# Two accumulating matmuls of an output projection in two neighbouring slots of TensorE instead of one

**Trace summary.** How to read it: one execution, slowest core, us unless ns; L and a number is a source line. 1 busy time by engine, 2 the same in 40 slices (tenths; PEclk the granted TensorE clock), 3 DMA queues, 4 the chain that set the end, 5 groups by cost and what they waited for, 6 DMA issues and landing times. The chain is left out here.

```text
span 1556.2 us, 47455 instructions
## 1 busy us (share of the span) xinstructions
PE 1282.0 (82%) x19488; PEld 738.5 (47%) x19488; DVE 805.9 (52%) x1772; ACT 904.1 (58%) x1692; POOL 685.6 (44%) x1405
## 2 busy tenths in 40 slices
PE   2584988898988777599999998899986688988885
PEld 1531554454545442355555554244433455555553
DVE  4253656565656537355555554712276355555543
ACT  0162555565546557377777776743375477777763
POOL 0004666565656420566666662011201566666630
PEclk9996999999999999799999999999998799999986
DMA  2502534353434400544444440000000654544423
GB/s 68 154 16 55 103 64 94 73 96 71 98 69 79 88 2 0 91 87 88 89 89 89 87 84 9 1 0 0 0 1 12 110 95 90 92 90 89 90 45 109
DMA packets 136906, 103.79 MB, mean 67 GB/s; under 512 B 14681, under 2 KB 136434, under 8 KB 136690
## 3 DMA queue, kind: packets, MB, share of 16 engines
q1 hardware_dynamic: 136690, 100.75, 33.2%
HBM read 9.08 MB, written 4.19 MB: 9 GB/s over the span
## 5 line engine op out<-in xcount | busy, mean ns | idle before, releaser
L555 DVE TENSOR_REDUCE negmax<-ps_nat 128x8 f32<-128x616 f32 (+1 forms) x384 | 361.2, 940 | 419.0 <-PE ps_nat L456 256.9
L644 ACT ACTIVATE p<-ps_st 128x1024 f32<-128x1024 f32 (+1 forms) x256 | 260.8, 1019 | 147.8 <-PE ps_st L490 147.7
L507 PE MATMUL ps_po<-p,vz 77*32 77x128 f32 (+1 forms) x6144 | 253.0, 283 | 26.6 <-issue 24.6
L456 PE MATMUL ps_nat<-stacks 64*128 64x77 bf16 (+1 forms) x3072 | 134.8, 209 | 76.2 <-DMA stacks<-parts 72.5
L507 PEld LDWEIGHTS ps_po<-p,vz 77*32 77x32 f32 (+1 forms) x6144 | 148.0, 110 | 65.2 <-issue 31.2
L673 POOL CAST nm<-negmax 128x32 bf16<-128x32 f32 x192 | 40.1, 209 | 314.4 <-DVE negmax L555 314.4
L483 PE MATMUL ps_st<-stacks 64*77 64x128 bf16 (+1 forms) x3072 | 158.3, 223 | 24.5 <-ACT p L644 22.1
L644 ACT ACTIVATE p<-ps_st,key_bias 77x1024 f32<-77x1024 f32 x128 | 141.5, 1105 | 59.8 <-PE ps_st L490 59.7
L687 POOL TENSOR_TENSOR ot<-vv,den 128x256 f32<-128x256 f32 x192 | 139.6, 727 | 73.5 <-ACT den L636 72.2
L456 PEld LDWEIGHTS ps_nat<-stacks 64*128 64x128 bf16 x3072 | 78.9, 97 | 176.1 <-issue 152.5
L699 POOL TENSOR_TENSOR whole<-whole,parts 128x512 f32<-128x512 f32 x96 | 98.3, 1024 | 137.1 <-ACT parts L607 137.1
(11 more groups left out here) (142 smaller groups left out, 2105.8 us busy)
## 6 DMA issues: line engine op xcount, KB each, us to landing
stacks<-parts SPq DMA_DIRECT2D x512, 128.0 KB, 3.3
stacks<-parts SPq DMA_DIRECT2D x256, 77.0 KB, 2.6
p<-in_x_dram SPq DMA_DIRECT2D x16, 256.0 KB
out_dram<-p SPq DMA_DIRECT2D x16, 256.0 KB, 2.4
p<-in_ctx_dram SPq DMA_DIRECT2D x16, 154.0 KB
ht<-in_L_xcond_adaLN_W_dram SPq DMA_DIRECT2D x1, 576.0 KB
w<-in_L_xcond_mlp_W_dram SPq DMA_DIRECT2D x2, 256.0 KB
wqkv<-in_L_xcond_qkv_W_dram SPq DMA_DIRECT2D x1, 192.0 KB
```

Of the source, the lines that this page charges most:

```text
L456: m = t.matmul(c.ps_nat[h][:, nk * g:nk * g + nk], qst[half(h), par, at, S * j:S * j + S], kst[half(h), par, at, nk * j:nk * j + nk], star ...
L507: m = t.matmul(bank[32 * g:32 * g + 32, S * p:S * p + S], c.vz[0:nk, i % 2, j, g, 32 * hh:32 * hh + 32], c.p[0:nk, hh, S * g:S * g + S], s ...
L555: v.tensor_reduce(c.negmax[:, step % 2, 8 * p:8 * p + 8].rearrange("p (h g) -> p h g", h=2), c.nat_pair[:].rearrange("p (h n) -> p h n", h ...
L644: a.activation(c.p[0:nk, 2 * p:2 * p + 2, :].rearrange("p h n -> p (h n)"), c.st_pair[0:nk, :], ACT.Exp, bias=bias).then_inc(exped, 1)
```

**Starting point.**

| | us |
|---|---|
| median of 3 runs (lowest to highest) | 1558.55 (1547.29 to 1561.41) |
| the profiled execution | 1558.07 |
| its span in the trace | 1556.2 |
| busy: PE, PEld | 1282.0 (82%), 738.5 (47%) |
| busy: ACT, DVE, POOL | 904.1 (58%), 805.9 (52%), 685.6 (44%) |
| output projections, PE L415, 192 instructions, mean 716 ns | 112.6 |
| mean granted TensorE clock over the span | 0.936 |

**Reference program.**

```python
def _attn(q, k, v, mask):                       # 16 heads of 8
    s = jnp.einsum('bqhd,bkhd->bhqk', q, k) * scale
    s = jnp.where(mask, s, jnp.finfo(s.dtype).min)
    return jnp.einsum('bhqk,bkhd->bqhd', jax.nn.softmax(s, axis=-1), v)

self_out = _attn(q, k, v, attn_mask).reshape(b, s, d) @ attn_out_W
x = x + g_msa * self_out                        # L0: self attention, 128 keys
cross = _attn(qc, kc, vc, cond_mask).reshape(b, s, d) @ co_W
x = x + g_x * cross                             # L0: cross attention, 77 keys
x = x + g_mlp * mlp_out                         # L0: MLP
return x_q + (out @ Wp + bp)                    # L1: cross attention, 77 keys
```

**Change tried.** The first product of the output projection stays in slot 5. The second one becomes a job of its own, "o2", that stands at the end of slot 6, behind values. The bank is handed to DVE behind the second product, so DVE reads it in slot 7 instead of slot 6; the loops of all engines run one iteration longer.

```diff
-    LAST = max(slot_jobs) + 2
+    LAST = max(slot_jobs) + 3
...
             def project(job):
                 kind, i = job
+                if kind == "o2":
+                    bank = pj(("o", i))
+                    t.matmul(bank[:], wo[:, 1, :], c.ot[:, i % 2, 1, :], start=False, stop=True).then_inc(pj_full, 1)
+                    return
...
                 if kind == "o":
                     pe.wait_ge(out_ready, G * i + G)
-                    for p in range(2):
-                        m = t.matmul(bank[:], wo[:, p, :], c.ot[:, i % 2, p, :], start=p == 0, stop=p == 1)
+                    t.matmul(bank[:], wo[:, 0, :], c.ot[:, i % 2, 0, :], start=True, stop=False)
+                    return
...
                 if u in slot_jobs:
                     project(slot_jobs[u])
+                if u - 1 in slot_jobs and slot_jobs[u - 1][0] == "o":
+                    project(("o2", slot_jobs[u - 1][1]))
...
+            ready_at = {u + (2 if job[0] == "o" else 1): job for u, job in slot_jobs.items()}
             for u in range(FIRST, LAST):
-                if rotate and u - 1 in slot_jobs:
-                    read(slot_jobs[u - 1])
+                if rotate and u in ready_at:
+                    read(ready_at[u])
...
-                if not rotate and u - 1 in slot_jobs:
-                    read(slot_jobs[u - 1])
+                if not rotate and u in ready_at:
+                    read(ready_at[u])
```

**Estimate beforehand.** PE's work between natural(8i) and the next unit's DVE maximum was taken to set the self attention's turn. Gains of 16, 6 and 1.5 us, total 23.5, from 1558.07 gave about 1534.5 us; range 1523 to 1554.

**After the run.** Faster: a run takes 1.4% less time than it did.

The changed kernel takes **1533.65 us** (median of 4 runs, 1529.72 to 1535.93) against 1558.52 before: ratio 0.9855, 95% interval 0.9822 to 0.9888. In a later set of runs of the same two (e11) it was 1532.11 against 1558.62, ratio 0.982 (0.9792 to 0.9848). The forecast was 1534.5. The profiled execution took 1535.93, its span 1534.1.

The account below looks back on a forecast made before the run.

Parts of the forecast that it names:

- D: Rival, chance 0.11: self attention's DMA wait falls to about 1.3, half-clock stretches get rarer, 9 us more gained: 1525.6.
- B: Rival, chance 0.14: longer slot 7 delays ACT's split, SP waits amid its 16 DMA issues, 10 us given back: 1544.6.
- The loop: Self attention: work between natural(8i) and the DVE maximum behind natural(8i+1) sets the 26.18 us turn; gain 16 us.
- (b): Measured part of a self attention turn: from DVE's maximum of unit 8i+1 to the first DMA issue; 4.78 us before.
- (a): Measured part of a self attention turn: from DVE's maximum of unit 8i to that of 8i+1; 5.02 us before.
- C: Rival, chance 0.12: the DMAs do not follow, their wait gains what slot 5 loses; only 7.5 us remain: 1550.6.
- Half a projection, 0.86 at full clock: Self attention, slot 5: moving the second product out saves PE 0.86 us a turn, all of which comes through.
- Half clock, nine turns at 1.5: Self attention: nine slow groups at 1.2 GHz each gain 1.5 us in slot 5, bounds 0.9 and 2.0.
- Slot 7, 0.45: Self attention: DVE's add, maximum, shuffle and copy make slot 8 start some 0.45 us later than by PE alone.
- (c): Measured part of a self attention turn: from the first DMA issue to the next maximum of a unit 8i; 16.52 us before.
- Third phase, 6 us: Third attention phase: slot 5 gains about 0.8, slot 6 loses 0.4; 0.4 us in 15 groups, bounds 0 and 12.
- Second phase, a gain of 1.5: Second attention phase: slot 5 shortens by 0.86, slot 6 hides only 0.1; 0.1 x 15 groups, bounds 0 and 5.

Follow-up runs that it names:

- e11: The change once more, in a later set of runs, against the kernel before: 1532.11 us against 1558.62, ratio 0.982.
- e7: Kernel before, with the whole projection of the self attention moved to slot 4, ahead of the DMA wait: 1531.83 us, ratio 0.9831.
- e4: Whole projection moved from slot 5 to slot 6 in all three phases: 1578.81 us, ratio 1.0135 against the kernel before.
- e10: Kernel before, plus one unread product ahead of natural(8i) in the self attention: 1545.42 us against 1558.62, ratio 0.9892.
- e6: Changed kernel, plus one unread product ahead of natural(8i) in the self attention: 1530.24 us, ratio 0.9831 against the kernel before.
- e3: Kernel before, with only DVE's add moved from slot 6 to slot 7, both products staying in slot 5: 1550.43 us, ratio 0.9956.

**Why the prediction was right.**

The time, the direction and the phase that carries it came as forecast, and so did most of its signs: the DMA waits stay (13, at 1.2 us), ACT's 0.74 in the third phase is gone, the second phase kept its length within 0.8 us and its clock of 1.00. From natural(8i) to the maximum behind natural(8i+1) it is 3.48 us at full clock where 3.3 was forecast, and 4.8 in most slow turns where 4.6 was. But two of the signs of being wrong were there too: a granted clock of 0.98 in the self attention (D), and SP waiting for the second L707 (B), at a small price. That the total came within 1 us is luck: its terms missed by up to 7 us, in both directions. By its steps:

*The loop.* Confirmed. (b) stays at 4.8 us whatever is moved, e7 and e4 move the same work out of (a) and differ by where it lands, and C, that the DMAs don't follow, is refuted.

*Half a projection, 0.86 at full clock, and the add, 0.25.* Together 1.1; measured 4.0 to 3.0 in (a), and 3.97 to 3.03 between e10 and e6: 0.94. The add is 0.3 (e3), so PE's half is worth 0.65 by difference, which is also what PE's starts say (1.82-1.15 = 0.67). The step "what could be late next is the exponential" named the wrong one: it is DVE's copy, and 0.2 us stay with it. I had not put the copy of slot 5 beside PE's new time.

*Half clock, nine turns at 1.5.* This is the term that was mis-sized most. A slow turn became 1.2 shorter (5.6 to 4.4), not 1.5, but four to five of eight slow turns are no longer slow. I had the wait's fall from 1.87 to 1.3 right (1.2) and gave its consequence to a rival with 0.11: D happened alongside A. The forecast of 16 us was 14 x 0.9 = 12.6 of work and 9 x 0.4 = 3.6 of slow turns that get shorter by more; measured were 19.7, about 9 of work and 11 of clock. Too much for the work and too little for the clock partly cancelled, and what was left, some 4 us, was made up by the rest of the kernel: 7.5 us were forecast for the other two phases, 4.3 measured, and 2 lost outside the three.

*Slot 6, 0.15 on the pace.* 0.05. *Slot 7, 0.45:* 0.57 measured, and the copy does hold the transposed maximum. By PE's own starts it is 0.32 and 0.30; the sum, 0.6, is the same and as forecast. I put slot 7 on the length of DVE's work; e3 shows that this costs nothing without the late end of the second half. *The second eight DMAs:* 6.3 forecast, 6.54 measured behind the first (5.66 before, where the prediction read 5.63), price 0.2 forecast, -0.1 to 0.3 by (c).

*Third phase, 6 us.* 5.0 in the profile, 3.8 by its slots, 2 over all profiles: too large. *Second phase, a gain of 1.5:* it lost 0.7. ACT's wait did go from slot 5. Before, a block of four, and after:

```profile
777.95 1.98 PE L415 MATMUL ps_pj<-ot,wo 128*128 128x512 f32 x4
...
779.77 0.22 PE L472 MATMUL ps_po<-eye_bf,nm 128*128 128x128 bf16 x1
```

```profile
760.11 1.13 PE L418 MATMUL ps_pj<-ot,wo 128*128 128x512 f32 x2
...
761.08 0.22 PE L476 MATMUL ps_po<-eye_bf,nm 128*128 128x128 bf16 x1
...
761.44 0.26 ACT L636 ACTIVATE mt<-ps_po 128x128 bf16<-128x128 bf16 x1
...
762.99 1.13 PE L405 MATMUL ps_pj<-ot,wo 128*128 128x512 f32 x2
...
764.04 0.18 PEld L460 LDWEIGHTS ps_nat<-stacks 64*128 64x128 bf16 x8 [0.76 <-issue]
...
764.66 0.26 PEld L487 LDWEIGHTS ps_st<-stacks 64*77 64x77 bf16 x8 [0.26 <-issue]
...
767.00 0.28 ACT L636 ACTIVATE mt<-ps_po 128x128 bf16<-128x128 bf16 x1 [0.51 <-PE ps_po L476]
```

But from 762.99 to natural at 764.04 it is 1.05 us where I had 0.86; this is the term that failed here. The block of four took 1.82 to the next start; the half left in slot 5 takes 0.97 (0.85 saved), and the half in slot 6 costs 1.05, so a projection in two pieces is 0.2 us dearer for PE. Half of that hides in the 0.1 that PE waited in slot 6, and the other 0.1 a group is the loss. In the third phase the half costs the same (1.06 from 1294.37 to 1295.43), and slot 6 on PE grew by 0.52 where I had 0.4.

**What to carry to other kernels.**

Before moving work on a busy engine, look for the place where it waits for something that was started long before, and ask which instruction started that: work between the two is on a loop, work ahead of the wait is free while it fits into the wait (e7: 1.8 of 1.9 us), and work behind the start can push a second release of the same queue (e4). Put beside the shortened engine every other releaser of the next instruction; here a copy stood 0.2 us behind the product that was taken away. And where a trace shows a low clock behind an engine's idle time, count that cost apart, with a run that adds filler work, before crediting an edit with it.

**What the runs showed that was not expected.**

TensorE got faster with more work. One unread product of two instructions in a wait of 1.9 us took 13 us off the kernel before (1558.62 to 1545.42; ratio 0.9892, 0.9845 to 0.9938), with the granted clock of the stretch at 1.00 instead of 0.95. The same product in the change, whose wait is 1.2 us, was worth 2 to 3 us, which the runs do not tell from nothing.
